# Cross-attention and quantised feed-forward on one core: chunk sums moved to GpSimd, turned weights copied by ScalarE, negated maxima in two steps, weight items spread over three groups of heads

### Which function is being tuned?

```python
def layer(x, ctx):
    q, k, v = heads(layernorm(x) @ wq.T + bq), heads(ctx @ wk.T + bk), heads(ctx @ wv.T + bv)
    probs = softmax(q @ k.T / sqrt(32))                 # 8 x 16 heads, 224 x 750
    x = x + merge(probs @ v) @ wo.T + bo
    y = layernorm(x)                                    # 1792 rows of 512
    h = silu(fp4_linear(y, w_gate)) * fp4_linear(y, w_up)    # 512 -> 1408
    return x + fp4_linear(h, w_down)                    # 1408 -> 512

def fp4_linear(x, w):     # both rounded in blocks of 16 to a grid of 8 magnitudes times max|block| / 6
    return quant_dequant(x) @ quant_dequant(w).T
```

### Which lines change?

Four things change in the attention stage. In groups 1 to 3 GpSimd adds a head's six chunks to one in three additions, of 448, 448 and 224 elements, the first as soon as four chunks are there; VectorE's additions and TensorE's wait for them go. ScalarE copies the turned weights out of PSUM in place of VectorE. The negation of the maxima takes two VectorE operations: zero minus the maximum, rounded, written straight into the tile that is turned, and the remainder; the copy goes. The steps of the four weight items of a batch, which stood at the heads of group 0 (the last ones at head 0 of group 1), are spread over groups 0 to 2, and the last item is turned as the first piece of group 3. The load of the next batch's items moves from group 2 to group 3. The three early maxima at the end of a unit follow each other, with no addition between them.

```diff
@@ -424,6 +424,13 @@
 NORM_AT = (3, 4, 4, 4)
 
 
+SCALES_AT = {(0, 0): 0, (0, 2): 1, (1, 1): 2, (2, 0): 3}
+MAGNITUDES_AT = {(0, 1): 0, (0, 3): 1, (1, 2): 2, (2, 1): 3}
+CODES_AT = {(0, 2): 0, (1, 0): 1, (1, 3): 2, (2, 2): 3}
+RATIOS_BEFORE = {(0, 0): 0, (0, 3): 1, (1, 2): 2, (2, 1): 3}
+VALUES_BEFORE = {(0, 3): 0, (1, 1): 1, (2, 0): 2, (2, 3): 3}
+
+
@@ -443,8 +450,8 @@
 
     pieces = {0: [("K", 0), ("V", 0), ("K", 1), ("V", 1), ("V", 2), ("V", 3), ("V", 4), ("V", 5)],
               1: [("K", 0), ("K", 1), ("T", 0), ("T", 1)],
-              2: [("K", 0), ("K", 1), ("T", 2), ("T", 3)],
-              3: [("K", 0), ("K", 1)]}[g]
+              2: [("K", 0), ("K", 1), ("T", 2)],
+              3: [("T", 3), ("K", 0), ("K", 1)]}[g]
...
         mx, neg = sb("mx", [QT, 2 * HG]), sb("neg", [QT, 4 * HG])
-        neg_hi = sb("neg_hi", [QT, 2 * HG], F32R)
+        zeros = sb("zeros", [QT, 2 * HG])
...
-                      "wT": [snap(b * W_BATCH + k + 1) for k in (2 * g - 2, 2 * g - 1)]}
+                      "wT": [snap(b * W_BATCH + k + 1) for kind, k in plans[g, last][1] if kind == "T"]}
...
+                    if g == G - 1 and not last:
 
                         sp.wait_ge(wT_ready, items_used)
                         load_items(next_b)
@@ -695,6 +702,8 @@
         def _(pool):
             pool.memset(ones[:, :], 1.0).then_inc(ones_ready, 1)
             pool.wait_ge(ones_ready, 1)
+            pool.memset(zeros[:, :], 0.0).then_inc(zeros_ready, 1)
...
@@ -711,6 +720,21 @@
                 nc.gpsimd.tensor_tensor(half_sum[:, h, :], probs[:, h, 0:3 * SQ],
                                         probs[:, h, 3 * SQ:6 * SQ], ALU.add).then_inc(sums_ready, 1)
 
+            def full_sums(b, g, h):
+
+                n = b * ((G - 1) * HG) + (HG * (g - 1) + h + 1)
+                two = half_sum[:, h, 0:2 * SQ]
+                pool.wait_ge(probs_ready, b * (G * PAIRS) + (PAIRS * g + HALF * h + 2))
+                nc.gpsimd.tensor_tensor(two, probs[:, h, 0:2 * SQ], probs[:, h, 2 * SQ:4 * SQ], ALU.add
+                                        ).then_inc(pair_added, 1)
+                pool.wait_ge(probs_ready, b * (G * PAIRS) + (PAIRS * g + HALF * h + HALF))
+                pool.wait_ge(pair_added, n)
+                nc.gpsimd.tensor_tensor(two, two, probs[:, h, 4 * SQ:6 * SQ], ALU.add
+                                        ).then_inc(three_added, 1)
+                pool.wait_ge(three_added, n)
+                nc.gpsimd.tensor_tensor(half_sum[:, h, 0:SQ], half_sum[:, h, 0:SQ],
+                                        half_sum[:, h, SQ:2 * SQ], ALU.add).then_inc(sums_ready, 1)
+
             pool.wait_ge(const_ready, 2)
             split_ctx(0)
 
@@ -718,15 +742,16 @@
                 for g in range(G):
                     for h in range(HG):
 
-                        k = h - 1 if g == 0 else W_BATCH - 1
-                        if k >= 0 and (g == 0 or g == 1 and h == 0):
+                        if (g, h) in VALUES_BEFORE:
+                            k = VALUES_BEFORE[g, h]
                             quant.values(pool, b * W_BATCH + k, k % 2, wt[:, k, :], 512)
-                        if g == 0:
-                            quant.ratios(pool, b * W_BATCH + h, h % 2, wt[:, h, :], 512)
+                        if (g, h) in RATIOS_BEFORE:
+                            k = RATIOS_BEFORE[g, h]
+                            quant.ratios(pool, b * W_BATCH + k, k % 2, wt[:, k, :], 512)
                         if h == 0:
 
                             wait(pool, pv_done, b * G + g)
-                        half_sums(b, g, h)
+                        (full_sums if g > 0 else half_sums)(b, g, h)
                     if g == 0 and not last:
                         split_ctx(b + 1)
...
@@ -778,10 +803,17 @@
                                                  ACT.Exp, scale=SCORE_SCALE).then_inc(probs_ready, 1)
                         elif op == "fill":
                             n, kind, k, quarter = at
-                            if kind == "T" or quarter < KC - 1:
+                            if kind != "T" and quarter < KC - 1:
                                 continue
                             act.wait_ge(piece_done, piece_number(b, g, n, last) + 1)
-                            if kind == "K":
+                            if kind == "T":
+
+                                wait(act, wT_stored[k % 2], b * 32 + 16 * (k // 2))
+                                nc.scalar.activation(
+                                    w_T[:, k % 2],
+                                    side_banks[side(g, n, last)][:, :].rearrange("p (c q) -> p c q", c=KC),
+                                    ACT.Copy).then_inc(wT_ready, 1)
+                            elif kind == "K":
                                 if k == 0:
 
                                     pb, pg = divmod(g + AHEAD - 2, G)
@@ -791,8 +823,8 @@
                                 nc.scalar.activation(
                                     v_sb[:, k, :], side_banks[side(g, n, last)][0:CH, :], ACT.Copy
                                 ).then_inc(v_ready, 1)
-                        elif op == "head" and g == 0:
-                            quant.magnitudes(act, b * W_BATCH + at[0], 512)
+                        elif op == "head" and (g, at[0]) in MAGNITUDES_AT:
+                            quant.magnitudes(act, b * W_BATCH + MAGNITUDES_AT[g, at[0]], 512)
                         elif op == "turn":
 
...
@@ -826,32 +858,16 @@
                 for n in tiles:
                     maximum(V, *divmod(n, 2))
 
-            def add_chunks(b, g, part):
-
-
-                h = slice(0, HG - 1) if part == 0 else slice(HG - 1, HG)
-                before = b * (2 * (G - 1)) + (2 * (g - 1) + part)
-                dve.wait_ge(sums_ready, b * (G * HG) + (HG * g + HG - 1 + part))
-                nc.vector.tensor_tensor(half_sum[:, h, 0:SQ], half_sum[:, h, 0:SQ],
-                                        half_sum[:, h, SQ:2 * SQ], ALU.add).then_inc(half_added, 1)
-                dve.wait_ge(half_added, before + 1)
-                nc.vector.tensor_tensor(half_sum[:, h, 0:SQ], half_sum[:, h, 0:SQ],
-                                        half_sum[:, h, 2 * SQ:3 * SQ], ALU.add
-                                        ).then_inc(chunk_sum_ready, 1)
-
             def negate(V):
 
                 dve.wait_ge(max_ready, V * (2 * HG) + 2 * HG)
 
                 wait(dve, mT_done, V)
-                nc.vector.tensor_scalar(neg_hi[:, :], mx[:, :], -1.0, None, ALU.mult
-                                        ).then_inc(neg_hi_ready, 1)
+                nc.vector.tensor_tensor(neg[:, 0:2 * HG].bitcast(F32R), zeros[:, :], mx[:, :],
+                                        ALU.subtract).then_inc(neg_hi_ready, 1)
                 dve.wait_ge(neg_hi_ready, V + 1)
-                nc.vector.tensor_copy(neg[:, 0:2 * HG], neg_hi[:, :].bitcast(F32)
-                                      ).then_inc(neg_copied, 1)
-                dve.wait_ge(neg_copied, V + 1)
                 nc.vector.scalar_tensor_tensor(out=neg[:, 2 * HG:4 * HG], in0=mx[:, :], scalar=-1.0,
-                                               in1=neg_hi[:, :].bitcast(F32), op0=ALU.mult,
+                                               in1=neg[:, 0:2 * HG], op0=ALU.mult,
                                                op1=ALU.subtract).then_inc(neg_ready, 1)
 
             def k_lo(g, bank, hh, count):
...
@@ -910,29 +927,17 @@
                             if kind == "K" and quarter == KC - 1:
                                 k_lo((g + AHEAD) % G, side(g, n, last), k,
                                      b * (2 * G) + (2 * (g + AHEAD) + k + 1))
-                            elif kind == "T":
-                                dve.wait_ge(piece_done, piece_number(b, g, n, last) + 1)
-
-                                wait(dve, wT_stored[k % 2], b * 32 + 16 * (k // 2))
-                                nc.vector.tensor_copy(
-                                    w_T[:, k % 2],
-                                    side_banks[side(g, n, last)][:, :].rearrange("p (c q) -> p c q", c=KC)
-                                ).then_inc(wT_ready, 1)
                         elif op == "head":
-                            h = at[0]
-                            k = h - 1 if g == 0 else W_BATCH - 1
-                            if k >= 0 and (g == 0 or g == 1 and h == 0):
-                                quant.codes(dve, b * W_BATCH + k, 512)
-                            if g == 0:
-                                if h == 0:
+                            if (g, at[0]) in CODES_AT:
+                                quant.codes(dve, b * W_BATCH + CODES_AT[g, at[0]], 512)
+                            if (g, at[0]) in SCALES_AT:
+                                k = SCALES_AT[g, at[0]]
+                                if k == 0:
                                     dve.wait_ge(items_loaded, b * 16 + 16)
```

(25 more changed lines are left out.)

### What does the profiler show before the change?

The page is one execution under the profiler, slowest core; times in us unless marked ns, Lnnn a source line. Parts: engine busy times, 40 slices in busy tenths (PEclk is TensorE's granted clock), DMA queues, the critical chain, the costliest instruction groups (busy, mean ns, idle before and its releaser), DMA issues. The chain is left out here.

```text
span 1245.0 us, 20679 instructions
## 1 busy us (share of the span) xinstructions
PE 1093.6 (88%) x7004; PEld 877.0 (70%) x7004; DVE 935.4 (75%) x1380; ACT 485.4 (39%) x900; POOL 471.7 (38%) x296
## 2 busy tenths in 40 slices
PE   1977989989889899799889889857899999999997
PEld 1976766767667677577567667535788888888885
DVE  8965788798896897986887986857966665666643
ACT  1441533534534443443344444345433333333321
POOL 7010533543534533543444444432333332232321
PEclk9998989999989999999899899778999999999998
DMA  6466335346254263253343451552111111111100
GB/s 218 137 193 148 92 98 159 90 119 166 52 154 119 52 171 101 75 152 98 97 139 97 111 139 44 168 181 102 34 51 57 63 42 42 42 42 59 46 23 25
DMA packets 84315, 124.45 MB, mean 100 GB/s; under 512 B 12336, under 2 KB 44080, under 8 KB 84272
## 3 DMA queue, kind: packets, MB, share of 16 engines
q1 hardware_dynamic: 84272, 123.88, 34.2%
HBM read 59.74 MB, written 27.00 MB: 70 GB/s over the span
## 5 line engine op out<-in xcount | busy, mean ns | idle before, releaser
L776 ACT ACTIVATE probs<-score_bank 125x448 f32<-125x448 f32 x384 | 202.2, 542 | 284.3 <-PE score_bank L971 280.1
L711 POOL TENSOR_TENSOR half_sum<-probs 125x672 f32<-125x672 f32 x128 | 218.3, 1711 | 176.8 <-ACT probs L776 176.5
L822 DVE TENSOR_REDUCE mx<-max_banks 112x1 f32<-112x752 f32 x256 | 233.0, 934 | 57.8 <-PE max_banks L950 57.0
L950 PE MATMUL max_banks<-kstack,qstack 96*112 96x376 f32 x512 | 151.5, 379 | 40.3 <-DVE mx L822 36.5
L971 PE MATMUL score_bank<-qstack,kstack 128*125 128x224 f32 x768 | 154.0, 289 | 6.7 <-DMA qstack<-mrow 3.5
L971 PEld LDWEIGHTS score_bank<-qstack,kstack 128*125 128x125 f32 x768 | 133.2, 192 | 29.8 <-ACT probs L776 12.1
L950 PEld LDWEIGHTS max_banks<-kstack,qstack 96*112 96x112 f32 x512 | 79.1, 185 | 98.2 <-DVE mx L822 59.2
L75 PE MATMUL gu_banks<-w_hi,yT_hi 128*128 128x512 f32 (+1 forms) x336 | 126.0, 375 | 3.6 <-DVE raw_buf L1416 3.6
L77 PE MATMUL gu_banks<-w_hi,yT_lo 128*128 128x512 f32 (+1 forms) x336 | 124.7, 371 | 0.0
L1085 PE MATMUL side_bank<-probs,v_sb 125*32 125x224 f32 x1536 | 111.0, 400 | 3.5 <-ACT v_sb L791 3.5
L75 PE MATMUL side_bank<-ctx_hi,early_w 128*128 128x376 f32 (+1 forms) x256 | 91.3, 357 | 11.9 <-POOL ctx_lo L704 8.8
(11 more groups left out here) (127 smaller groups left out, 2331.5 us busy)
## 6 DMA issues: line engine op xcount, KB each, us to landing
kstack<-kT_hi SPq DMA_DIRECT2D x256, 93.8 KB, 2.2
raw_buf<-ctxT SPq DMA_DIRECT2D x8, 1500.0 KB, 7.0
kstack<-kT_lo SPq DMA_DIRECT2D x128, 93.8 KB, 2.2
qstack<-q_s SPq DMA_DIRECT2D x96, 112.0 KB, 2.3
w_s<-w_T SPq DMA_DIRECT2D x33, 256.0 KB, 2.1
wt<-w_items SPq DMA_DIRECT2D x8, 1024.0 KB, 6.2
early_w<-w_s SPq DMA_DIRECT2D x4, 1024.0 KB, 6.8
late_lo<-w_s SPq DMA_DIRECT2D x5, 768.0 KB, 6.7
```

The source lines that it names most:

```text
L711: nc.gpsimd.tensor_tensor(half_sum[:, h, :], probs[:, h, 0:3 * SQ], probs[:, h, 3 * SQ:6 * SQ], ALU.add).then_inc(sums_ready, 1)
L776: nc.scalar.activation(probs[:, h, 2 * cp * SQ:2 * (cp + 1) * SQ], score_banks[(HALF * h + cp) % 2][0:CH, 0:2 * SQ], ACT.Exp, scale=SCORE_ ...
L822: nc.vector.reduce_max(mx[:, 2 * h + t:2 * h + t + 1], max_banks[0:QT, t, :, 0:KH], AX.XY).then_inc(max_ready, 1)
L950: last = nc.tensor.matmul(max_banks[0:QT, t, s, 0:KH], qstack[0:96, g, h, t * QT:(t + 1) * QT], kstack[0:96, g, h, k0:k0 + KH], start=True ...
```

### What were the times without the change?

| what | value |
|---|---|
| median of 3 runs | 1253.43 us |
| the runs | 1242.94 to 1258.09 us |
| profiled execution, span of its instructions | 1245.0 us |
| TensorE busy (share of the span) | 1093.6 us (88%) |
| VectorE | 935.4 us (75%) |
| ScalarE | 485.4 us (39%) |
| GpSimd | 471.7 us (38%) |
| mean granted TensorE clock | 0.956 |

### Did it help?

Change in run time: +1.1%.

| | time | ratio to the kernel before, 95% interval |
|---|---|---|
| before | 1252.9 us (1242.9 to 1258.1) | 1 |
| changed | 1267.2 us (1259.7 to 1272.4) | 1.0112 (1.0067 to 1.0158) |

The account below looks back on a forecast made before the run. TensorE's own work, broken by waits for VectorE, was taken to bound the attention stage. Of some 52 us of waits 60%, 31 us, would return, less 5 us for new GpSimd waits: 1253 - 26 = 1227 us, range 1206 to 1248.

Parts of the forecast that it names:

- 5 us for new waits: Attention stage: loss allowed for TensorE's new waits on GpSimd, 5 us, set against the 31 us gained.
- 31 us of waits for VectorE: Attention stage, 150 to 920 us: the 60% of some 52 us of TensorE's waits for VectorE expected back.
- the two waits that it meant to shorten: TensorE's waits, 150 to 920 us: 35.2 us ahead of products for row maxima, 16.6 us ahead of turning weight items.
- hidden behind the products with V unless GpSimd lags: End of a group: the 672 elements GpSimd adds after the last exponentials, 1.6 us, would not delay TensorE.
- the low part of K follows sooner: VectorE after the negation: without the copy, low K and the turned items come sooner, easing a 16.6 us wait.
- the 60% that the prediction took: Share of TensorE's 52 us of waits expected back, 31 us; context's low part, quantiser's steps and reciprocal still stand between maxima.
- 2.65 us a head: GpSimd's sums in three of four groups: 1,120 elements per head at 1.59 us per 672, 1.06 us more.
- 102 was forecast: GpSimd's added work for 96 heads: about 102 us, mostly in its idle time.
- One wait instead of two: VectorE's negation: with the copy gone, about one wait for a GpSimd sum per unit remains.
- The strongest way to the other side: Context-splitting group: GpSimd lags, holding ScalarE, TensorE, VectorE; 64 us lost, near 1286 us; slower by over 2%: 0.08.
- within 2% of the kernel before: Whole kernel: time within 2% of before, chance 0.42; faster by over 2% had 0.50.

### Why was the prediction wrong?

**The main cause.** The kernel became 1.1% slower (1267.2 us, ratio 1.0112) because two parts of the change, the sums on GpSimd and the new places of the weight items, each made new waits for TensorE that cost more than VectorE's relief gave back. With neither of the two, so only with the copies on ScalarE and the short negation, the kernel took 0.9941 of the time before. With the sums on GpSimd added it took 1.0087 (1.5% more), with the items in their new places added 1.0181 (2.4% more), with both, the change as made, 1.0112 (1.7% more). The larger lever of the kernel as made is GpSimd's work: three additions per head, four heads one after the other, finish a unit's sums later than TensorE wants them. To hand the sums back to VectorE is no cure while the items stay in their new places: that is the kernel of 1.0181. With one of the three additions left out (the last two chunks of keys are then missing from the denominators) the same kernel took 1230.0 us, 1.7% less than before. The second lever is which bank each piece uses: with everything else of the change in place and the item between the two K pieces in groups 2 and 3, the kernel took 1.0013 of the time before, 1.0% less than the change as made; with the sums back on VectorE the same reordering took it from 1.0181 to 0.9997.

**The step that failed in the sum: 5 us for new waits.** The prediction gave back 31 us of waits for VectorE and took 5 us for new waits on GpSimd. Between 150 and 820 us of the profiled executions, the two waits that it meant to shorten (maxima and turned items, 50.4 us) fell by 16.0 us, and three waits rose by 33.2 us: for the sums from 1.8 to 16.9 us, for the normalised output from 2.9 to 11.7, and for the low part of K ahead of the products with V from 0 to 9.3. The last two come from the items' places, for which the prediction had no term at all.

**The step behind it: "hidden behind the products with V unless GpSimd lags".** The prediction counted 672 elements, 1.6 us, behind the last exponentials. But GpSimd takes the heads one after the other, and this serial chain, 12.4 us for four heads at 3.1 us without a wait, was never set against the length of the unit (16 to 21 us in groups 1 to 3) and the item steps in it. In one unit of group 2 the last head's first addition began at 546.25 us, 3.5 us after that head's last exponentials had ended (542.75), because the head before it and an item were still in hand; the last sum came at 549.33, and TensorE, done with the products, waited 1.95 us for it. This came once a batch. In the last two units, which have no K pieces and so little else for TensorE to do, it waited 3.11 and 1.62 us.

**The turned items' wait was misread.** It was said that the low part of K follows sooner and with it the turned items. Their wait rose from 16.6 to 19.8 us. The step was right for the kernel without the spreading: with the sums on GpSimd, the short negation and the items in their old places, TensorE did not wait for the turned items at all. VectorE's order after the change was not looked at: it puts the scales of an item into group 1 ahead of the last maxima and the negation (from 518.15 to 520.38 us in one unit, the negation from 522.11). Moving the items changes three things beside VectorE's load. The products with V of group 2 use the bank of the last K piece instead of a turned item's, and waited 9.3 us for it. Group 3 begins with the short piece of an item, so its K piece reaches the bank of the products before VectorE has normalised, and waited 11.7 us against 2.9. And the codes of an item stand ahead of that low part of K. The item steps also came to run beside GpSimd's sums: the codes step took 976 ns in the mean where it had taken 692, and the last of the scale steps (L119) 689 ns where it had taken 182, together some 24 us more of VectorE between 150 and 920 us; two other steps (L114, L141) became shorter by 9 us.

**VectorE's relief was real, its value was put too high.** VectorE was busy 110 us less, and the wait ahead of the products for the maxima fell from 33.8 to 14.6 us. That this is 57% of it, near the 60% that the prediction took, is in part luck: with the sums back on VectorE and the items in their new places that wait was 18.5 us as well, and with only the copies and the short negation, at nearly the same busy time of VectorE (901.4 against 908.7 us), it was 30.6. So part of the fall goes with the items' new places and not with the sums; likely because group 0 has fewer item steps between its maxima, and because TensorE, held up elsewhere, comes to the maxima later. No run separates the two. Of both waits together 16.0 of 50.4 us came back, a third and not 60%. The two small parts, which give VectorE some 34 us (935.4 to 901.4 us busy), are worth 0.6% (0.9941, interval 0.9892 to 0.9989).

**The price of GpSimd's work was too low.** 2.65 us a head was forecast by scaling with the elements; the rows say 3.17, and GpSimd's busy time rose by 129 us where 102 was forecast. Single additions without a collision took 1.64, 1.14 and 0.66 us for 672, 448 and 224 elements: a slope of (1.64 - 0.66) / 448 = 2.19 ns an element and a fixed part of 0.66 - 224 x 0.00219 = 0.17 us. The three additions without a collision are 2.94 us, and with 0.08 us from each to the next, which waits for it by a semaphore, 3.10 us. The forecast had one fixed part and no such gap; those two make most of the difference, and collisions, in which an addition of 224 elements took 0.81 us in the mean and not 0.66, the rest. By the Trainium skill, GPSIMD Engine Reference, section 3.1, a two-input addition costs about 2.6 cycles of 1.2 GHz an element, an estimate of 2.17 ns; the slope here agrees.

**The negation still collides.** One wait instead of two was forecast, and that held in the changed kernel: 646 ns in the mean for zero minus the maximum and 167 for the second operation, against 489 + 532 + 167 ns for the three operations before. It does not follow from the shorter chain alone: with only the two small parts the two operations took 466 and 529 ns, so both met a GpSimd sum. Before, two operations on 8 elements took 1.24 and 1.52 us where a GpSimd sum ran, and each ended within 0.1 us of the end of such a sum (the three sums that ran from 517.90 to 522.67 us taken as equally long). By the Trainium skill, "SBUF — State Buffer", section Who interferes with whom, a VectorE instruction with two SBUF inputs contends with a GpSimd instruction that reads SBUF, over a pair of ports that is locked exclusively. This case agrees: after, the 8-element subtraction, whose two inputs are in SBUF, took from 0.16 to 1.10 us.

**The strongest way to the other side named the right engine.** It named a GpSimd that falls behind, with 2.65 us lost in each of 24 units and a time near 1286 us. GpSimd did fall behind, but TensorE's wait for sums rose by 16 us over the attention stage (2.5 to 18.5), a quarter of the 64 us, and it came elsewhere: the wait for sums showed at the end of group 2 and in the last two units, not in the group that splits the context, and ScalarE's wait for GpSimd ahead of the magnitudes fell from 36.8 to 24.0 us where it was to rise. That the time stayed within 2% of the kernel before was given 0.42, faster by more 0.50.

### What carries over to other kernels?

Before work is moved to an engine that is "mostly idle", add up its serial chain in one unit of the pipeline, with the fixed cost of each instruction, and set it against the length of that unit and the moment at which the next engine wants the last result; the average busy share (38% here before the change) says nothing about that. A move in a fixed plan of pieces also changes which bank each piece inherits and which wait stands ahead of it: write down the bank and its last reader for the piece before and after. Where one change has four parts, price each by itself, because here the two large ones each lost time and hid part of each other.

### What did the runs show of the hardware?

The granted clock is worth watching where TensorE waits often. At one and the same place of the program, behind the turned items of a batch, TensorE had waited 2.37 us before the change (until 523.50 us) and 2.82 us after it (until 524.01). In the 2 us from 526, before (columns: us, busy time of PE, PEld, DVE, ACT, POOL, granted clock, DMA share, GB/s):

```profile
526.00:528.00 2.00, 1.83 (x30) 0.69 (x18) 2.00 (x2) 0.00 (x0) 1.13 (x1) 1.00 0.30 114
```

and after:

```profile
526.00:528.00 2.00, 2.00 (x18) 0.75 (x17) 0.97 (x2) 0.00 (x0) 1.92 (x2) 0.50 0.36 134
```

So it ran at 2.4 GHz in the one and at 1.2 GHz in the other. Sixteen products with V took 0.96 us before (at 525.45) and 1.72 us after (at 526.61). A wait of this kind comes seven times; the rows show the clock at 0.50 at or soon behind five of them before and behind all seven after. So the kernel before has such stretches too.

The last turning of maxima to the start of the feed-forward stage, before:

```profile
805.26:828.72 23.46, 14.77 (x139) 8.70 (x140) 13.46 (x17) 9.24 (x21) 9.02 (x7) 0.80 0.35 120
```

and after:

```profile
812.10:842.32 30.22, 17.77 (x145) 11.18 (x143) 5.92 (x9) 10.26 (x23) 19.09 (x21) 0.67 0.30 102
```

With the two waits for sums in this stretch the mean clock fell from 0.80 to 0.67 of full speed, and the stretch, 6.8 us longer, holds over half of the whole loss of the profiled execution (12.9 us). TensorE's busy time in it grew by 3.0 us. Three executions of the changed kernel beside the profiled one had mean clocks of 0.939, 0.939 and 0.934 and took 1267.1, 1267.3 and 1272.4 us, the profiled one 0.948 and 1259.7; executions of the kernel before, in the last set of experiments, went from 1245.6 us at 0.959 to 1257.8 us at 0.947. That a wait costs more than its length because of the clock behind it is likely from this; how much of the 1.1% it makes was not separated.
